# Three biases of a transformer-like block, added by GpSimd in float32 to the residual rows instead of by products on TensorE

### Which function is being tuned?

```python
x = x + mamba(layernorm(x))                    # in-projection, convolution, scan, gate, out-projection
x = x + ffn(layernorm(x))                      # fp6 quantised x and weight, out = xd @ wd.T + bias
x = x + attention(layernorm(x))                # 16 heads of 16, causal; y @ W_proj + b_proj
x = x + ffn(layernorm(x))                      # the same weight and bias again
```

### Which lines change?

The bias products and the bfloat16 rows behind them go. The two biases are kept as float32 on all 128 partitions (`bias_sb`), and GpSimd adds them in place, two tiles at a time, to rows that are kept for the residual: to `x_res` once the layer norm of the ffn has read it, to `x_mid` once the next layer norm has read it, and to `x_b` once the last layer norm has read it. The sums of VectorE (`add1`, `add3`) and the store of `x_mid` wait for them.

```diff
-        def bias_rows(out_cols, rows, start=False, stop=True):
-            return nc.tensor.matmul(out_cols, ones_h[:], rows[:], start=start, stop=stop)
+        def add_bias(b, tiles):
+            return nc.gpsimd.tensor_tensor(tiles, tiles, bias_sb[:, b:b + 1, :].to_broadcast([P, 2, D]), ALU.add)
...
                     dve.wait_ge(prep_pe, 2)
-                    done(nc.vector.tensor_tensor(b_rows[:, 1, :], b_rows[:, 1, :], ps[0:B3, 1, 0:D], ALU.add))
-                    for b, rows in ((0, b_ffn_h), (1, b_att_h)):
-                        for m in range(3):
...
+                    done(nc.vector.tensor_tensor(bias_sb[:, 1, :], bias_sb[:, 1, :], ps[:, 1, 0:D], ALU.add))
...
                     def store_mid(s):
-                        sp.wait_ge(sem["residual1"], at("residual1", s, NU))
+                        sp.wait_ge(sem["mid_biased"], at("mid_biased", s, NU))
...
-                            if bias is not None:
-                                last = bias_rows(cols, bias)
...
+                @block.gpsimd
+                def _(pool):
+                    for s in range(n_seq):
+                        for u in range(NU):
+                            if u == 0:
+                                pool.wait_ge(sem["applied1"], at("applied1", s, TPH))
+                            if u == NU // 2:
+                                pool.wait_ge(sem["applied1_late"], at("applied1_late", s, TPH))
+                            add_bias(0, x_res[:, 2 * u:2 * u + 2, :]).then_inc(sem["res_biased"], 1)
+                        for u in range(NU):
+                            pool.wait_ge(sem["applied2"], at("applied2", s, 2 * u + 2))
+                            add_bias(1, x_mid[:, 2 * u:2 * u + 2, :]).then_inc(sem["mid_biased"], 1)
...
                         dve.wait_ge(sem["branch1"], at("branch1", s, u + 1))
+                        dve.wait_ge(sem["res_biased"], at("res_biased", s, u + 1))
...
-                            last = bias_rows(cols, b_att_h)
...
-                            last = bias_rows(cols, b_ffn_h)
...
+                    def out_bias(s, par):
+                        pool.wait_ge(sem["applied3"], at("applied3", s, NT))
+                        for u in range(NU):
+                            add_bias(0, x_b[:, par, 2 * u:2 * u + 2, :]).then_inc(sem["out_biased"], 1)
+
                     for s in range(n_seq):
                         for y in range(NG * NSET):
                             if DIAGONAL[y % NSET]:
                                 causal(s, y)
+                            if s >= 2 and y == NSET + HALF_END[0]:
+                                out_bias(s - 2, s % 2)
+                            if s == n_seq - 1 and y == 3 * NSET + HALF_END[0]:
+                                out_bias(s - 1, 1 - s % 2)
+                    out_bias(n_seq - 1, 1)
...
                         dve.wait_ge(sem["branch3"], at("branch3", s, u + 1))
+                        dve.wait_ge(sem["out_biased"], at("out_biased", s, u + 1))
```

More of the change, by code:

```diff
@@ L45 @@
 VW = NT * NH * (HS + 1)
-B3 = 96
 EXP_MIN, EXP_MAX = math.expm1(1e-4), math.expm1(1.0)
@@ L151 @@
     "dt_log": NC, "decay": NC, "scanned": NC, "skipped": NC, "gated": NC,
-    "branch0": NU, "residual0": NU, "quant1": NHALF * QZ, "branch1": NU, "residual1": NU,
+    "branch0": NU, "residual0": NU, "quant1": NHALF * QZ, "res_biased": NU, "mid_biased": NU, "out_biased": NU,
+    "branch1": NU, "residual1": NU,
     "qk_proj": 8, "qk_hi": 8, "qk_rest": 8, "qk_mid": 4, "qk_lo": 4, "v_proj": NU, "v_ready": NU,
@@ L199, in build_program @@
         one = sb("one", [P, 1])
-        ones_h = sb("ones_h", [B3, P], BF16)
-        b_ffn_h = sb("b_ffn_h", [B3, D], BF16)
-        b_att_h = sb("b_att_h", [B3, D], BF16)
+        bias_sb = sb("bias_sb", [P, 2, D])
         w_ffn_t = sb("w_ffn_t", [P, KC, D])
@@ L315, in build_program @@
             v_aug = fsb("v_aug", [P, NT, NH, HS + 1])
-            b_rows = rest[0:B3, 0, 0:2 * D].rearrange("p (b d) -> p b d", b=2)
             first_loads = [
@@ L324, in build_program @@
                 (w_proj_sb[:], w_proj.rearrange("(k p) n -> p k n", p=P)),
-                (b_rows[:, 0, :], b_ffn.partition_broadcast(B3)),
-                (b_rows[:, 1, :], b_proj.partition_broadcast(B3)),
+                (bias_sb[:, 0, :], b_ffn.partition_broadcast(P)),
+                (bias_sb[:, 1, :], b_proj.partition_broadcast(P)),
             ]
@@ L338, in build_program @@
             ]
-            split_h = part[0:B3, 0, 0, 0:D]
-            PREP_TURN = 16
+            PREP_TURN = 13
             with nc.Block() as block:
@@ L397, in _ @@
                     done(nc.vector.memset(one[:], 1.0))
-                    done(nc.vector.memset(ones_h[:], 1.0))
-                    done(nc.vector.memset(b_ffn_h[:], 0.0))
-                    done(nc.vector.memset(b_att_h[:], 0.0))
                     nc.vector.memset(stats1[:], 1.0).then_inc(stats_made, 1)
@@ L467, in _ @@
                     for k in range(KC):
-                        last = nc.tensor.matmul(ps[0:B3, 1, 0:D], b_v[:, k:k + 1].to_broadcast([P, B3]),
+                        last = nc.tensor.matmul(ps[:, 1, 0:D], b_v[:, k:k + 1].to_broadcast([P, P]),
                                                 w_proj_sb[:, k, :], start=k == 0, stop=k == KC - 1)
@@ L542, in turn, with tile_pair @@
                         return last
-                    def tile_pair(u, lhs, weight, chunks, bias=None):
+                    def tile_pair(u, lhs, weight, chunks):
                         for a in range(2):
@@ L549, in tile_pair @@
                                 last = nc.tensor.matmul(cols, lhs[:, k, t * P:(t + 1) * P], weight[:, k, :],
-                                                        start=k == 0, stop=bias is None and k == chunks - 1)
-                            if bias is not None:
-                                last = bias_rows(cols, bias)
+                                                        start=k == 0, stop=k == chunks - 1)
                         return last
@@ L593, in ffn1 @@
                             pe.wait_ge(sem["residual0"], at("residual0", s, u + 3))
-                        tile_pair(u, xt, w_ffn_t, KC, b_ffn_h).then_inc(sem["branch1"], 1)
+                        tile_pair(u, xt, w_ffn_t, KC).then_inc(sem["branch1"], 1)
                     def state_in(s):
@@ L1250, in proj @@
                             for k in range(KC):
-                                nc.tensor.matmul(cols, y_t[:, k, a * P:(a + 1) * P], w_proj_sb[:, k, :],
-                                                 start=k == 0, stop=False)
-                            last = bias_rows(cols, b_att_h)
+                                last = nc.tensor.matmul(cols, y_t[:, k, a * P:(a + 1) * P], w_proj_sb[:, k, :],
+                                                        start=k == 0, stop=k == KC - 1)
                         last.then_inc(sem["branch2"], 1)
@@ L1268, in ffn3 @@
                             for k in range(KC):
-                                nc.tensor.matmul(cols, xt_c[:, k, t * P:(t + 1) * P], w_ffn_t[:, k, :],
-                                                 start=k == 0, stop=False)
-                            last = bias_rows(cols, b_ffn_h)
+                                last = nc.tensor.matmul(cols, xt_c[:, k, t * P:(t + 1) * P], w_ffn_t[:, k, :],
+                                                        start=k == 0, stop=k == KC - 1)
                         last.then_inc(sem["branch3"], 1)
```

### Where does the old version spend its time?

How to read it: one execution, slowest core, us unless ns; L and a number is a source line. 1 busy time by engine, 2 the same in 40 slices (tenths; PEclk the granted TensorE clock), 3 DMA queues, 4 the chain that set the end, 5 groups by cost and what they waited for, 6 DMA issues and landing times.

```text
span 3754.4 us, 62316 instructions
## 1 busy us (share of the span) xinstructions
PE 3560.0 (95%) x21960; PEld 1926.7 (51%) x21960; DVE 3205.6 (85%) x5943; ACT 2377.2 (63%) x4226; POOL 354.1 (9%) x524
## 2 busy tenths in 40 slices
PE   6999999999999997799999999999999999999997
PEld 3555555555555554345455455455545545545544
DVE  6899999999999987688888988988888888898884
ACT  5566666666666654276666666766666666676664
POOL 0000000000000000111111111111111111111110
PEclk8999999999999998799999999999999999999999
DMA  2122222222222221644334433443344433444311
GB/s 81 40 90 89 87 80 87 80 79 82 79 79 79 79 80 68 125 73 78 70 68 75 75 78 55 75 86 61 65 83 74 68 74 65 75 75 81 52 30 45
DMA packets 160025, 278.11 MB, mean 74 GB/s; under 512 B 26929, under 2 KB 77297, under 8 KB 151601
## 3 DMA queue, kind: packets, MB, share of 16 engines
q1 hardware_dynamic: 159792, 275.02, 31.9%
HBM read 172.18 MB, written 101.71 MB: 73 GB/s over the span
## 4 chain that ended last, share of the span: by engine, by line
PE 47%; DVE 9%; ACT 3%; issue 1%; DMA 0%; SPq 0%; DVEq 0%
PE ps L1225 12%; PE ps L1186 12%; PE ps L1208 11%; DVE m_part L1512 6%; PE ps L1269 3%; PE ps L1251 3%; PE ps L1190 3%; ACT prob L1411 2%; PE ps L1234 1%; PE ps L209 1%; PE ps L1260 1%; ACT xn_c L1429 1%; DVE xn_c L277 1%; DVE xq_c L272 0%; DVE qs_c L263 0%
## 5 line engine op out<-in xcount | busy, mean ns | idle before, releaser
L1411 ACT ACTIVATE prob<-ps 128x512 f32<-128x512 f32 (+1 forms) x2432 | 1270.5, 581 | 697.0 <-PE ps L1208 587.1
L1512 DVE TENSOR_REDUCE m_part<-ps 128x1 f32<-128x512 f32 (+3 forms) x2432 | 1448.4, 655 | 248.8 <-PE ps L1190 136.2
L1186 PE MATMUL ps<-k_stack,q_stack 96*128 96x512 bf16 (+3 forms) x3072 | 850.7, 331 | 58.7 <-DVE m_part L1512 36.0
L1208 PE MATMUL ps<-q_stack,k_stack 128*128 128x512 bf16 (+3 forms) x3072 | 817.0, 326 | 8.1 <-issue 3.8
L1225 PE MATMUL ps<-prob,v_sb 128*17 128x512 f32 (+3 forms) x6144 | 570.9, 489 | 0.0
L1495 POOL TENSOR_SCALAR_AFFINE_SELECT prob<-prob 128x512 f32<-128x512 f32 x512 | 333.4, 663 | 1842.9 <-ACT prob L1411 1842.9
L1186 PEld LDWEIGHTS ps<-k_stack,q_stack 96*128 96x128 bf16 x3072 | 288.5, 98 | 378.4 <-DVE m_part L1512 229.6
L531 PE MATMUL ps<-xt,w_in_sb 128*128 128x512 f32 x1024 | 463.4, 600 | 10.0 <-PEq L343 6.3
L1208 PEld LDWEIGHTS ps<-q_stack,k_stack 128*128 128x128 bf16 x3072 | 268.6, 97 | 255.6 <-ACT prob L1411 78.4
L1190 PE MATMUL ps<-mask_qk,ident_h 128*128 128x128 bf16 x2048 | 395.3, 221 | 0.0
L531 PEld LDWEIGHTS ps<-xt,w_in_sb 128*128 128x128 f32 x1024 | 190.3, 192 | 230.7 <-issue 212.5
(11 more groups left out here) (143 smaller groups left out, 4307.3 us busy)
## 6 DMA issues: line engine op xcount, KB each, us to landing
parts_dram<-part SPq DMA_DIRECT2D x192, 256.0 KB, 2.1
q_stack<-parts_dram SPq DMA_DIRECT2D x384, 128.0 KB, 4.4
k_stack<-parts_dram SPq DMA_DIRECT2D x384, 128.0 KB, 6.7
v_dram<-v_aug SPq DMA_DIRECT2D x16, 1088.0 KB, 4.2
v_sb<-v_dram SPq DMA_DIRECT2D x16, 1088.0 KB, 6.1
x_ahead<-in_L_attn_a_x SPq DMA_DIRECT2D x16, 1024.0 KB, 5.4
x_res<-in_L_attn_a_x SPq DMA_DIRECT2D x16, 1024.0 KB, 7.4
mid_dram<-x_mid SPq DMA_DIRECT2D x16, 1024.0 KB, 5.0
```

What stands on the lines that cost most here:

```text
L1186: last = nc.tensor.matmul(out_cols, q_stack[0:STACK, h, qt * P:(qt + 1) * P], k_stack[0:STACK, h, seg * BANK:seg * BANK + w], start=True, ...
L1208: last = nc.tensor.matmul(ps[:, E_BANK[x % 3], m * w:(m + 1) * w], k_stack[:, h, kb * P:(kb + 1) * P], q_stack[:, h, q0:q0 + w], start=Tru ...
L1411: nc.scalar.activation(prob[:, y % PROBS, j * PACK[i]:(j + 1) * PACK[i], 0:w], ps[:, E_BANK[x % 3], 0:PACK[i] * w].rearrange("p (h q) -> p ...
L1512: nc.vector.tensor_reduce(m_part[:, seg, j:j + heads, qt], src, axis=AX.X, op=ALU.max, negate=True).then_inc(sem["max_read"], 1)
```

### How fast was the old version?

| what | value |
|---|---|
| profiled execution, its own time | 3756.3 us |
| its span | 3754.4 us |
| busy TensorE, VectorE, ScalarE, GpSimd | 95%, 85%, 63%, 9% |
| TensorE and VectorE busy in 600 to 800 us (front) | 193.15 and 181.77 us of 200 |
| TensorE and VectorE busy in 3000 to 3200 us (attention) | 194.97 and 172.68 us of 200 |
| GpSimd busy in the same stretches | 0.00 and 31.34 us |
| granted TensorE clock, mean | 0.983 |
| bias products (L209) | 256 with the ffn's bias, 128 with the projection's |

### What was expected?

TensorE and VectorE share the front stage; the attention stage is TensorE's. Gains of 33 us against costs of 21 us (20 for x_res, 1 for the last sequence) gave -12 us: 3743 us, range 3716 to 3770.

### What happened to the run time?

Slower: a run takes 2.0% more time than it did.

The kernel after the change takes 3829.33 us (3826.71 to 3833.07, 4 runs) against 3755.57 us before (3753.92 to 3759.09, 4 runs): a ratio of 1.0195, 95% interval 1.0182 to 1.0207. It is slower by 74 us.

The account below looks back on a forecast made before the run.

Parts of the forecast that it names:

- the prediction's sum of -33 + 21 us: Whole kernel: 33 us gained from removed products and shorter preparation, 21 us lost to GpSimd's additions, together -12 us.
- The products are worth about 0.11 us each: TensorE: 384 bias products removed, about 0.11 us each; gains 24 us attention stage, 7 us front stage, 2 us preparation.
- GpSimd has time, and no consumer should wait: GpSimd: 12 additions added per sequence, estimated 1.2 us each; it has time for them and no consumer waits.
- The additions to x_res cost VectorE 1.3 us of 4.8 per sequence: Front stage, quantising and convolution: additions to x_res hold up VectorE's two-SBUF-operand operations while TensorE waits, costing about 20 us.
- The additions to x_mid cost nothing: Front stage: the forecast's sum held no VectorE loss for GpSimd's additions to x_mid.
- The strongest way to the other side: Front stage, x_res stretch: GpSimd and VectorE fully exclude each other, 48 us lost against 33, about 3772 us; slower overall 0.22.
- the mask's rise from 634 to 1618 ns: GpSimd's 128x512 mask select stretches from 634 to 1618 ns; read as a sign that GpSimd shares something with VectorE.

### Why was the prediction wrong?

The prediction was 3743 us, range 3716 to 3770, faster with a chance of 0.56; measured were 3829 us. The main cause is that GpSimd's float32 additions, put beside VectorE in the front stage, hold VectorE up for 5.8 us in every round of 90 us (means of the lengthened operations against the kernel before), on the path that VectorE shares with TensorE. A second cause, a third of its size, is that the store of x_mid, which now waits for GpSimd, delays the load of x_ahead (the input rows of a later sequence) behind it in the same queue.

The attention stage begins at 1538.1 us before and at 1644.0 us after. This loss of 105.9 us can be laid out in steps, each the difference of the starts in two kernels: without any addition in the front stage (and its biases left out) the change gives 14.2 us (1538.1 to 1523.9); additions to x_res alone cost 48.1 us (to 1572.0, about 3 us of it a longer preparation that only this one of these kernels has); adding those to x_mid, with the loads ahead of the store, 42.9 us (to 1614.9); and the loads behind the store, 29.1 us (to 1644.0). The attention stage gives 28.9 us back, and -14.2 + 48.1 + 42.9 + 29.1 - 28.9 = 77 us, the difference of the profiled spans. Against the prediction's sum of -33 + 21 us, the gains were 10 us larger, the additions to x_res cost 48 us and not 20, and 43 us for x_mid and 29 us for the load were not in it.

Point by point:

- *The products are worth about 0.11 us each; 24 us in the attention stage, 7 us in the front stage, 2 us of preparation.* Right in mechanism and slightly low. The attention stage became 28.9 us shorter, about 256 x 0.11 us in full; the front round fell by 0.6 us in the kernel without additions, 9 us in all; the preparation is shorter by nearly 5 us (the first statistics of x_ahead in the front rounds begin at 31.3 us, not at 36.2). The sum of gains was 42 us, by the span of the kernel without front-stage additions, where I had 33.
- *GpSimd has time, and no consumer should wait.* GpSimd had the time: an addition takes 1.25 to 1.27 us alone, where I had estimated 1.2, and 1.37 us in the median beside the scaling of x_mid. But a consumer did wait, and I had not followed it. The diff moves the store's wait from VectorE's sum to GpSimd's last addition, and the loads of x_res and x_ahead stand behind that store. VectorE stood for x_ahead for 20.1 us in 8 rounds. With the loads put ahead of the store that wait is gone and the kernel takes 3801 us, 28 us less.
- *The additions to x_res cost VectorE 1.3 us of 4.8 per sequence.* The place was right and the size was half of the true one: the convolution, the operation that writes `part` and a 128x32 scaling of the quantising lose 1.08 + 1.17 + 0.57 = 2.8 us per round, and the additions to x_res alone cost 48 us. VectorE has hardly a gap there: in the round looked at, the operation that writes `part` lost 1.1 us and the convolution 1.0 us, each most of an addition of 1.27 us, and the scaling 0.6 us.
- *The additions to x_mid cost nothing.* They were left out of the sum without a reason, and this is the step that failed. The scalings of x_mid in the norm, which they run beside, have one SBUF operand, and I had taken only operations with two for exposed. They went from 408 to 764 ns, 2.85 us per round, and TensorE waits 2 us per round behind them; 42.9 us in the steps above. With the loads ahead of the store and these additions moved behind the norm, the scaling is at 406 ns again, and the kernel takes 3762 us where it took 3801.
- *The strongest way to the other side, full exclusion in the stretch of x_res: 3772 us.* The mechanism was the right one, and its 48 us are what the additions to x_res cost. The kernel with these additions alone, with the projection's bias as products, takes 3775 us; that its time comes so near 3772 is in part luck, since its 128 products cost 13 us that the estimate doesn't have and the gains are 9 us above it. The true time lies 57 us above the estimate because two more costs, the additions to x_mid and the late load, were not in it.

That the two engines exclude each other for whole operations could have been seen in the trace of before only in part: the mask's rise from 634 to 1618 ns fits one wait of 0.98 us, most of a VectorE operation of 1.2 us, better than a slowdown by a share. I took it for weak contention. Eight additions of 1.27 us would give at most 10.2 us per round; VectorE lost 5.8 us. What it lost is what the round lost: by the lengths of its operations VectorE is held up for 2.8 us with the additions to x_res alone, 3.3 us with those to x_mid moved behind the norm, and 5.8 us with the loads ahead of the store and all additions in place, and these kernels' rounds are 2.7, 3.1 and 5.6 us above that without additions (88.9 us).

The Trainium skill, page "SBUF — State Buffer", section "Who interferes with whom", states that a VectorE instruction with two SBUF inputs contends with a GpSimd instruction that reads SBUF and not with one that only writes, that VectorE's two-port modes contend with GpSimd, and that whoever comes second is blocked for the whole instruction. The runs agree with the first two: the convolution takes 1371 ns in the mean beside additions and 1280 with a memset of 1.22 us in place of each addition, as long as in the kernel before (1281), and the scaling of x_mid takes 764 and 800 where it took 408. The trace agrees with the third where one encounter can be seen: the 128x32 scaling, 0.18 us long before, ends at 894.51 us, and GpSimd's pair beside it at 894.47. The page "VectorE: DVE Perf Modes", section "Mode 2×_2P — use both read ports for one tensor", puts tensor_scalar between SBUF operands into that mode; no row names the mode, but all the one-operand operations that were held up here (the scalings of 128x32 and of x_mid and the capping of dt_sb) are of that kind, and the reduction of the quantising, at 1216 ns, was not held up.

What stays open is how much of the loss TensorE's lower clock carries (0.96 in 400 to 1200 us, 1.00 before). It was never changed by itself. In the three kernels just named the lengths leave nothing over for it; in the kernel with memsets they leave 1 us per round.

### What carries over to other kernels?

Before an elementwise operation goes to GpSimd, list the VectorE operations that will run beside it. Here those with two SBUF operands, and scalings from SBUF to SBUF, waited for it, up to nearly its whole length, while reductions and operations with a PSUM operand did not. Count its time as VectorE's time unless it lies beside such operations or a gap; moving four additions by a few microseconds was worth 39 us here. And when a store gets a new condition, read what stands behind it in the same queue: a load that nobody had counted cost 28 us.

### What did the runs show of the hardware?

A short VectorE operation isn't safe: the scaling of 128x32, 181 ns long, took up to 1301 ns beside a GpSimd memset. In the front stage GpSimd waits as well, 2368 ns at most for an addition that takes 1265 ns at least.

TensorE's clock falls in the middle of a stage in which it is 92% busy (736.69 of 800 us). In the kernel after the change TensorE waits 3.51 us for the rescaling ahead of 908.64 and 2.05 us for ub_sb ahead of 927.88; the granted clock of the stretches around and behind these waits is lower, down to half, which is 1.2 GHz. Stretches of 5 us, kernel after (busy times of the five engines, then the granted clock, the DMA share and GB/s):

```profile
905.48:910.48 5.00, 1.84 (x9) 1.85 (x10) 4.75 (x6) 5.00 (x11) 0.00 (x0) 0.76 0.00 0
...
925.48:930.48 5.00, 2.95 (x13) 0.96 (x10) 4.24 (x7) 3.10 (x6) 2.63 (x2) 0.81 0.22 90
930.48:935.48 5.00, 5.00 (x21) 2.49 (x22) 2.71 (x5) 2.44 (x5) 0.00 (x0) 0.51 1.00 286
```

The next stretch, 935.48 to 940.48, is at 1.00 again. In the kernel before, where the two longest waits of such a round were 1.71 and 0.80 us, every stretch had 1.00. The small products of state_sb, some of which fall into the slow stretch, take 770 ns on average in 400 to 1200 us, and 639 ns in the kernel before.
